# A decoder layer on one core: softplus by batch, narrower bias products, decays in SBUF, and four PSUM banks for row maxima

## The diff under test

The softplus goes batch by batch: batch 0 ahead of the loop, batches 1 to 3 in the first 30 steps of the loop, one of its ten operations in each step, on half as many elements as before. The constant bias beyond the clipping distance is subtracted from the tables, for each tile of 128 queries, so a bias product takes 192 of 256 key columns, or three of four blocks of 64 queries; the fillers that keep TensorE busy (`keep_warm`) read the same smaller table. The decays `dA` go from PSUM banks 4 and 5 to the first four tiles of `rows_s` in SBUF, and these banks join the ring of row maxima. The third parts of the second half of q and k move from VectorE to GpSimd, the zeroing of the first tiles of `rows_s` moves behind the loop, and the early loads of expert weights start two groups later.

```diff
@@ -44,6 +44,7 @@
 QB = P // 2
+BAND = P + QB
 EXPERTS, DFF = 4, 1024
@@ -83,7 +84,7 @@
         flip2 = sb("flip2", [P, QB], F16)
-        hank_hi = sb("hank_hi", [P, KT, SEQ], F16)
+        hank_hi = sb("hank_hi", [P, KT, BAND], F16)
@@ -240,7 +241,7 @@
         ps = stack.enter_context(nc.psum_tensor("ps", [P, 8, HALF], F32))
-        dA = [ps[:, 4 + i, :].rearrange("p (k l) -> p k l", k=KT) for i in range(2)]
+        dA = [rows_s[:, KT * i:KT * (i + 1), :] for i in range(2)]
@@ -340,6 +341,7 @@
         N_SSM = 8 * 16
+        SOFT_STEPS = len(LOG1P) + 1
@@ -364,7 +366,16 @@
+        LOOP_BANKS = (0, 1, 4, 5)
         H_BANK = 1
+
+        def far_a(qt):
+
+
+            return hankel[:, qt, SEQ - 1:SEQ] if qt == 0 else hankel[:, qt, 0:1]
+
+        def far_b(qt):
+            return hankel2[:, SEQ // QB - 1, SEQ - 1:SEQ] if qt == 0 else hankel2[:, 0, 0:1]
@@ -530,7 +541,7 @@
                     sp.wait_ge(part_out[1], 16 * 12)
-                if slot == 2 * QUADS:
+                if slot == 2 * QUADS + 2:
                     sp.wait_ge(dtu_ready, BATCH)
@@ -544,7 +555,7 @@
                     load_stack(b + 2, 1)
-                if b >= 2 and qd % 2 == 0 and early:
+                if slot >= 2 * QUADS + 2 and qd % 2 == 0 and early:
                     load_gate_up(*early.pop(0))
@@ -583,7 +594,7 @@
             pool.wait_ge(pe_fill, FILL["v3"] + 1)
-            link(g.memset(rows_s[:, :, :], 0.0))
+            link(g.memset(rows_s[:, 2 * KT:SLOTS, :], 0.0))
@@ -619,16 +630,19 @@
             def weigh_input(b):
-                pool.wait_ge(dt_ready, b // 2 + 1)
+                pool.wait_ge(dt_ready, b + 1)
                 cols = slice(b * SEQ, (b + 1) * SEQ)
                 g.tensor_tensor(dtu[:, :, cols], dts[:, :, cols], u[:, :, cols], ALU.mult).then_inc(dtu_ready, 1)
                 pool.wait_ge(dtu_ready, b + 1)
+            for n in range(2):
+                pool.wait_ge(part_ready[n][1], 2)
+                g.tensor_tensor(parts[n][2][:, :, HALF:TOK], rest[n], parts[n][1][:, :, HALF:TOK],
+                                ALU.subtract).then_inc(part_ready[n][2], 1)
             weigh_input(0)
             pool.wait_ge(scan_in, 1)
             inject(0)
             inject(1)
-            weigh_input(1)
@@ -663,12 +677,15 @@
                     routing_constants()
-                if m in (STATES + 6, STATES + 9):
-                    weigh_input(2 + (m > STATES + 6))
+                if m % SOFT_STEPS == 2 and 0 < m // SOFT_STEPS < BATCH:
+                    weigh_input(m // SOFT_STEPS)
                 if m + 2 < STATES * BATCH:
                     inject(m + 2)
                 if not on_vector(m):
                     weigh_state(m)
+
+            pool.wait_ge(scanned, STATES * BATCH)
+            link(g.memset(rows_s[:, 0:2 * KT, :], 0.0))
@@ -826,7 +843,7 @@
                 for _ in range(count):
-                    mm(ps[:, bank, :], flip[:, :], hank_hi[:, :, :].rearrange("p q k -> p (q k)"), start=True,
+                    mm(ps[:, bank, 0:KT * BAND], flip[:, :], hank_hi[:, :, :].rearrange("p q k -> p (q k)"), start=True,
                        stop=True)
@@ -869,8 +886,8 @@
             def bias_a(bank, b, pair, qt):
-                mm(ps[:, bank, :].rearrange("p (h k) -> p h k", h=2), flip[:, :],
-                   hank_hi[:, qt:qt + 1, :].broadcast_to([P, 2, SEQ]), start=False, stop=True,
+                mm(ps[:, bank, :].rearrange("p (h k) -> p h k", h=2)[:, :, QB * qt:QB * qt + BAND], flip[:, :],
+                   hank_hi[:, qt:qt + 1, :].broadcast_to([P, 2, BAND]), start=False, stop=True,
                    skip_group_check=True).then_inc(turned, 1)
@@ -897,7 +914,7 @@
                 view = ps[:, bank, :].rearrange("p (h q) -> p h q", h=2)
-                for c in range(SEQ // QB):
+                for c in range(kt, kt + BAND // QB):
                     last = mm(view[:, :, c * QB:(c + 1) * QB],
@@ -1004,6 +1021,7 @@
             keep_warm(9)
+            turns.banks = LOOP_BANKS
             pe.wait_ge(ones_in, 64)
@@ -1014,7 +1032,7 @@
                     if (b, qd) == (BATCH - 1, 4):
-                        turns.banks = (0,)
+                        turns.banks = (0, 4, 5)
                     for i in range(4):
@@ -1348,9 +1366,9 @@
-            def third_part(n, hf):
-                dve.wait_ge(part_ready[n][1], hf + 1)
-                v.tensor_tensor(parts[n][2][:, :, half(hf)], rest[n], parts[n][1][:, :, half(hf)],
+            def third_part(n):
+                dve.wait_ge(part_ready[n][1], 1)
+                v.tensor_tensor(parts[n][2][:, :, half(0)], rest[n], parts[n][1][:, :, half(0)],
                                 ALU.subtract).then_inc(part_ready[n][2], 1)
@@ -1371,17 +1389,17 @@
-            def softplus(hf, step):
-
-                poly, e = ta[:, :, half(hf)], spt[:, :, half(hf)]
+            def softplus(b, step):
+                cols = slice(b * SEQ, (b + 1) * SEQ)
+                poly, e = ta[:, :, cols], spt[:, :, cols]
                 if step == 0:
-                    dve.wait_ge(sp_exp, hf + 1)
+                    dve.wait_ge(sp_exp, b // 2 + 1)
                     link(v.tensor_scalar_mul(poly, e, LOG1P[-1]))
                 elif step < len(LOG1P):
                     link(v.scalar_tensor_tensor(out=poly, in0=poly, scalar=LOG1P[-1 - step], in1=e, op0=ALU.add,
                                                 op1=ALU.mult))
                 else:
-                    link(v.tensor_tensor(dts[:, :, half(hf)], dts[:, :, half(hf)], poly, ALU.add))
+                    link(v.tensor_tensor(dts[:, :, cols], dts[:, :, cols], poly, ALU.add))
                     dve.sem_inc(dt_ready, 1)
@@ -1406,12 +1424,12 @@
             v.tensor_copy(xpT, bank[:, DM:DM + KT * XR].rearrange("p (k r) -> p k r", k=KT)).then_inc(dve_evac, 1)
-            third_part(0, 0)
+            third_part(0)
             dve.wait_ge(ld_ssm, N_SSM)
             v.tensor_scalar_mul(cw, cw, 0.5)
             link(v.tensor_scalar_mul(cb, cb, 0.5))
             conv(0, 0)
-            third_part(1, 0)
+            third_part(1)
             conv(1, 0)
@@ -1419,9 +1437,15 @@
             dve.wait_ge(hank_in, 64)
-            v.tensor_copy(hank_hi[:, :, :], hankel)
-            link(v.tensor_copy(hank2[:, :, :], hankel2))
-            link(v.tensor_tensor(hank2[QB:P, :, :], hankel2[QB:P, :, :], hank2[QB:P, :, :], ALU.subtract))
+            for qt in range(KT):
+                v.tensor_scalar(hank_hi[:, qt, :], hankel[:, qt, QB * qt:QB * qt + BAND], far_a(qt), None, ALU.subtract)
+            for qt in range(KT):
+                two = slice(2 * (1 - qt), 2 * (1 - qt) + 2)
+                link(v.tensor_scalar(hank2[:, two, :], hankel2[:, two, :], far_b(qt), None, ALU.subtract))
+            for qt in range(KT):
+                two = slice(2 * (1 - qt), 2 * (1 - qt) + 2)
+                link(v.scalar_tensor_tensor(out=hank2[QB:P, two, :], in0=hankel2[QB:P, two, :], scalar=far_b(qt)[QB:P, :],
+                                            in1=hank2[QB:P, two, :], op0=ALU.subtract, op1=ALU.subtract))
             dve.sem_inc(hank_ready, 1)
@@ -1547,8 +1571,8 @@
             dve.wait_ge(ld_route, 32)
-            chores = [lambda n=n: third_part(n, 1) for n in range(2)] + [lambda k=k: put_u(k, 1) for k in range(KT)] + \
-                     [lambda step=step: softplus(0, step) for step in range(len(LOG1P) + 1)]
+            chores = [lambda k=k: put_u(k, 1) for k in range(KT)] + \
+                     [lambda step=step: softplus(0, step) for step in range(SOFT_STEPS)]
             for n, unit in enumerate(A_UNITS[0, -1]):
@@ -1565,18 +1589,19 @@
             dve.sem_inc(scan_in, 1)
+            turns.banks = LOOP_BANKS
             for b in range(BATCH):
                 for qd in range(QUADS):
                     if (b, qd) == (BATCH - 1, 4):
-                        turns.banks = (0,)
+                        turns.banks = (0, 4, 5)
                     for i in range(4):
                         m = 2 * (QUADS * b + qd) + i // 2
                         for unit in quarter(A_UNITS[b, qd], i):
                             maxima(*unit)
                         if i % 2 == 0:
                             scan(m)
-                        elif b == 0 and 2 <= qd <= 6:
-                            softplus(1, 2 * (qd - 2) + i // 2)
+                        elif m < SOFT_STEPS * (BATCH - 1):
+                            softplus(1 + m // SOFT_STEPS, m % SOFT_STEPS)
                         if b and (qd, i) == (1, 1):
                             put_y(b - 1)
                         if b >= 2 and (qd, i) == (1, 2):
```

## The computation

```python
# attention: 32 heads of 8; the bias depends on k - q, clipped to -63..63
rel = clip(pos[None, :] - pos[:, None] + 63, 0, 126)
scores = einsum('bhqd,bhkd->bhqk', q, k) / sqrt(8) + rel_pos[rel].mean(-1)
x = layernorm(x + (softmax(scores) @ v) @ wo.T)
# state-space block: 256 channels, 16 states, 256 positions
u = silu(conv1d(in_proj(ctx)) + conv_b)
dt_low, Bm, Cm = split(x_proj(u))
d = softplus(dt_proj(dt_low) + dt_proj_b)
A = -exp(A_log)
for t in range(256):
    state = state * exp(d[t] * A) + (d[t] * u[t]) * B[t]
    y[t] = sum_n state * C[t]
x = layernorm(x + (y + D * u) * silu(x))
# feed-forward: 4 experts of width 1024, each token goes to its best one
x = layernorm(x + top_w * expert[top_idx](x))
```

## Where the time went without the edit

| | us |
|---|---|
| median of 3 runs (lowest, highest) | 500.29 (497.85, 501.47) |
| the profiled execution, its span | 497.18, 495.2 |
| TensorE busy in the span | 444.8 (90%) |
| VectorE busy | 324.0 (65%) |
| GpSimd busy | 222.6 (45%) |
| ScalarE busy | 199.6 (40%) |
| window 95 to 115: VectorE, TensorE, GpSimd busy of 20 | 19.62, 16.79, 15.33 |
| window 220 to 250: VectorE, TensorE, GpSimd busy of 30 | 24.56, 28.89, 23.66 |

### One profiled run, no edit

How to read it: one execution, slowest core, us unless ns; L and a number is a source line. 1 busy time by engine, 2 the same in 40 slices (tenths; PEclk the granted TensorE clock), 3 DMA queues, 4 the chain that set the end, 5 groups by cost and what they waited for, 6 DMA issues and landing times.

```text
span 495.2 us, 8238 instructions
## 1 busy us (share of the span) xinstructions
PE 444.8 (90%) x2779; PEld 223.3 (45%) x2780; DVE 324.0 (65%) x621; ACT 199.6 (40%) x392; POOL 222.6 (45%) x239
## 2 busy tenths in 40 slices
PE   5899958977999999999999998878899999999993
PEld 3445223332344444444444443533446666666652
DVE  2696898999987788867887766467303333343344
ACT  2564407534554575645755567111011111221120
POOL 2000109978886789855998489000450111111001
PEclk9989966989999999999999999979799999999998
DMA  8799961262182633932445210493110000000000
GB/s 229 128 246 146 261 230 44 86 108 86 45 150 87 101 91 100 218 112 104 154 171 170 65 45 1 171 357 109 35 51 0 11 15 8 11 11 11 11 2 8
DMA packets 39367, 49.39 MB, mean 100 GB/s; under 512 B 4664, under 2 KB 32673, under 8 KB 39334
## 3 DMA queue, kind: packets, MB, share of 16 engines
q1 hardware_dynamic: 36322, 46.65, 36.1%
q0 software_dynamic: 1056, 2.10, 1.3%
q10 hardware_dynamic: 1956, 0.21, 0.4%
HBM read 40.72 MB, written 8.91 MB: 100 GB/s over the span
## 4 chain that ended last, share of the span: by engine, by line
PE 71%; DVE 18%; issue 4%; POOL 3%; ACT 2%; DMA 1%; POOLq 0%; SPq 0%; DVEq 0%
PE ps L1086 15%; PE ps L841 9%; PE ps L1102 8%; PE ps L872 6%; PE ps L868 6%; PE ps L914 5%; PE ps L901 4%; DVE arena L1381 4%; DVE arena L1397 4%; PE ps L741 3%; DVE arena L1440 3%; PE ps L1094 2%; PE ps L754 1%; PE ps L945 1%; PE ps L953 1%
## 5 line engine op out<-in xcount | busy, mean ns | idle before, releaser
L1262 ACT ACTIVATE arena<-ps 128x512 f32<-128x512 f32 x128 | 76.1, 595 | 98.0 <-PE ps L901 97.9
L1397 DVE TENSOR_REDUCE arena<-ps 128x2 f32<-128x512 f32 x128 | 86.7, 686 | 26.7 <-PE ps L872 24.4
L619 POOL TENSOR_TENSOR arena<-arena 128x512 f32<-128x512 f32 x60 | 76.7, 1278 | 38.3 <-DVE arena L1440 38.3
L613 POOL TENSOR_TENSOR arena<-arena 128x512 f32<-128x512 f32 x64 | 90.1, 1408 | 0.3
L1086 PE MATMUL ps<-arena 128*128 x176 | 77.5, 593 | 0.6 <-ACT arena L1288 0.6
L1440 DVE TENSOR_TENSOR_SCAN arena<-ps,arena 128x512 f32<-128x512 f32 x60 | 72.8, 1213 | 2.3 <-ACT ps L1225 1.2
L841 PE MATMUL ps<-arena,identf 128*128 128x512 f32 x128 | 68.5, 625 | 0.0
L1225 ACT ACTIVATE ps<-arena 128x255 f32<-128x255 f32 x128 | 60.4, 473 | 11.3 <-DVEq L1567 11.3
L868 PE MATMUL ps<-arena 48*128 48x256 bf16 x256 | 50.7, 279 | 12.9 <-issue 4.7
L1665 DVE TENSOR_TENSOR arena<-arena,ps 128x1024 f32<-128x1024 f32 x11 | 13.4, 1220 | 66.1 <-ACT arena L1292 66.1
L872 PE MATMUL ps<-hank_hi,flip 128*128 128x512 f16 x128 | 51.2, 400 | 0.0
(11 more groups left out here) (200 smaller groups left out, 535.8 us busy)
## 6 DMA issues: line engine op xcount, KB each, us to landing
arena<-bc_d SPq DMA_DIRECT2D x32, 512.0 KB, 4.2
arena<-in_L_ffn_Wg SPq DMA_DIRECT2D x8, 512.0 KB, 5.8
arena<-in_L_ffn_Wu SPq DMA_DIRECT2D x8, 512.0 KB, 5.7
arena<-in_L_ffn_Wd SPq DMA_DIRECT2D x4, 1024.0 KB, 11.3
arena<-kp_d SPq DMA_DIRECT2D x8, 384.0 KB, 7.7
arena<-qp_d SPq DMA_DIRECT2D x8, 384.0 KB, 9.9
qp_d<-arena SPq DMA_DIRECT2D x4, 384.0 KB, 9.8
kp_d<-arena SPq DMA_DIRECT2D x4, 384.0 KB, 9.7
```

What stands on the lines that cost most here:

```text
L613: g.tensor_tensor(dBu[m % 3], dtu[:, :, b * SEQ:(b + 1) * SEQ], over_k(bcr[c % BC_RING][:, m % 2, 0, :]), ALU.mult).then_inc(dbu_ready, 1)
L619: g.tensor_tensor(h, h, over_k(bcr[m // 2 % BC_RING][:, m % 2, 1, :]), ALU.mult).then_inc(hc_ready, 1)
L1262: A(prob[2 * (slot % 2) + kt][:, pr * HALF:(pr + 1) * HALF], ps[:, 2 + n % 2, :], ACT.Exp).then_inc(p_ready, 1)
L1397: v.tensor_reduce(negm[b % 2][:, qt, 2 * pair:2 * pair + 2], ps[:, bank, :].rearrange("p (h k) -> p h k", h=2), axis=AX.X, op=ALU.max).the ...
```

## A guess before measuring

The prediction took a state step to be bound by one scan and two GpSimd products in series, as both exclude each other. Sum: 500.3 + 25 (21 and 4 in the loop) - 8 = 517 us, range 488 to 528.

## Timing with the edit

New time over old: 1.0557, so slower.

| | before | after |
|---|---|---|
| median (10 runs each, lowest to highest), us | 500.58 (497.14 to 504.69) | 527.94 (525.8 to 528.91) |
| ratio, 95% interval | | 1.0557 (1.0528 to 1.0586) |
| span of the profiled execution, us | 495.2 | 524.0 |
| busy: TensorE, VectorE, GpSimd, us | 444.8, 324.0, 222.6 | 444.7, 357.5, 265.9 |

The kernel became slower by 5.6%. VectorE shows 33.5 us and GpSimd 43.3 us more busy time, while TensorE shows the same although its products are narrower; the clock it was granted, over the whole span, fell from 0.959 to 0.917 of full speed.

What follows compares the result with a forecast made beforehand.

Steps and rivals of the forecast that it cites:

- the scan would join the exclusion: State loop: with two SBUF operands the scan and GpSimd's products exclude each other; a step takes 3.75 us, say 3.85.
- The strongest way to the other side: State loop: scan too slow per element to collide, TensorE's relief shows; about 487 us. Chance of a faster kernel: 0.23.
- The first 30 steps: First 30 state steps, each with a half-size softplus step (0.62 us): about 4.4 us each, 30 x 0.7 = +21 us.
- The steps behind that: Steps 31 to 56: 26 x 0.15 = +4 us; the last eight, with lighter GpSimd work, change little.
- The 8 us taken off for the start and the end: Ahead of the loop -4 to -6 us, at the end 1 us gain at most; the sum takes off 8.
- The start of the loop: Ahead of the loop: halved softplus and subtractions moved to GpSimd shorten VectorE, stores and row-maximum transfers also gate; -4 to -6 us.
- Behind the loop: After the state steps: the end gains 1 us at most, the expert phase is untouched.
- TensorE's relief: State loop: narrower bias products save at most 0.4 us of a 3.70 us step; some 0.25 us over 48 steps if showing.

## Afterwards

### Why the prediction had the mechanism right and the size too small

The forecast was 517 us (488 to 528), 16.7 us more than before; 527.94 us were measured, 27.4 us more. The main cause of the slowdown is the move of the decays to SBUF. With it the scan on VectorE reads two SBUF operands, and GpSimd's products read SBUF too; the two then take turns instead of overlapping. Two kernels with the rest of the change and two banks for the row maxima, which differ in that move alone, took 507.28 us with the decays in PSUM and 535.09 us with them in SBUF. The kernel before with that one move took 531.53 us, 6.15% more than without it (interval 5.3 to 7.0%); the full change took 5.6% more. In the three profiled kernels with the decays in PSUM a scan into SBUF took 1211 to 1225 ns, in the three with them in SBUF 1208 to 2316 ns.

- **That the scan would join the exclusion** was inferred before the result from the softplus step, the only VectorE operation in the loop that read two SBUF operands (1.24 us ahead of the loop, 1928 ns beside GpSimd). That held. In the trace after, 37 of the 38 scans that took over 1.3 us were issued while a product ran, and these 37 ended 1.07 to 1.09 us behind it; 31 products that were issued while a scan ran ended 1.05 to 1.08 us behind the scan. This is what the Trainium skill says in "SBUF — State Buffer", Who interferes with whom: a VectorE instruction with two SBUF inputs contends with a GpSimd instruction that reads SBUF. By the Trainium skill's summary of the same page ("Summary: rules for kernel authors") the second one to issue blocks until the first finishes, and the trace agrees but for a small part: in one pair the times were 1.59 us for the scan and 2.19 us for the product, against 1.21 and 1.27 alone, and 1.08 and 1.07 us behind the end of the first are 0.13 and 0.20 us less than a full operation.
- **The strongest way to the other side**, that a scan is slow enough per element not to collide, fell with the same counts. Its price of 487 us is not borne out either: with all scans back at 1212 ns, and two banks for the row maxima, the rest of the change still took 507 us.
- **The first 30 steps** were put at +21 us and measured +18.1. That the term came out near is partly luck, as it was a sum with parts of both signs: in a row of kernels that add one part at a time, narrow bias products gave 1.5 us, the softplus by batch with GpSimd's subtractions and the remaining edits cost 11.5, the decays 10.7, and the further banks gave 2.6. The forecast had the softplus step at 0.62 us, half of a whole one; it took 1316 ns against 1928 ns for a whole one, with thirty of them in place of ten, in a stretch where VectorE was already busy 39.1 of 40 us (95 to 135 us of the kernel before). That this is what the 11.5 us are is argued from these numbers; the softplus was not run apart.
- **The steps behind that are one of the two terms that failed.** A step was priced as one scan and two GpSimd products in series, 3.75 us, 3.85 with hand-over, which made +4 us up to step 56 and nothing for the rest. Steps 30 to 62 took 127.5 us, 3.98 each, against 118.4, 3.70 each: +9.1, and the end of the loop +1.7 more, so 10.8 us in place of 4. The three operations alone need less than the sum has: where GpSimd does nothing but products, one product by C starts at 238.68 us and the next at 242.06 us, 3.38 us a step. What the sum left out is the rest of GpSimd's program, the scaling and gate products of each batch. Between steps 30 and 62, from one turn of the gated rows on TensorE to the other, GpSimd spent 95.8 us on the products of the steps and 25.0 us on its other instructions, and stood idle for 6.7 us; in the kernel before these were 76.8, 16.2 and 25.5 us. The idle time that had room for the other instructions was used up: GpSimd was busy 30.00 of 30 us from 220 to 250 us. TensorE waited for its gate product 16.7 us in three waits, where it had waited 1.9; two of them, 6.8 and 6.2 us, lie in these steps.
- **The 8 us taken off for the start and the end are the other.** Their parts, 4 to 6 us at the start and at most 1 us at the end, make 5 to 7 us; no reason is given for the rest. Measured were 2.3 us less at the start and 2.2 us more at the end, nothing in sum.
- **The start of the loop** was put 4 to 6 us earlier and came 2.3 us earlier. In the chain after, what ends last there is no VectorE work but the transfer of row maxima, 6.70 us from 64.99 us on, which the shorter softplus does not shorten. The prediction named that gate and still counted most of the saving.
- **Behind the loop** 1 us of gain was allowed at most and the expert phase taken as untouched; it took 2.2 us longer. Most of that is one group: the sixteen products that open the expert phase took 8.84 us with a granted clock of 0.81, where they took 7.14 us at 1.00 in the kernel before. They took 8.78 to 9.67 us in all four other kernels too, also with the narrow products alone and with the decays alone, so which part of the change does it stays open.
- **TensorE's relief** was bounded at 0.4 us a step; it stood in the way to the other side and not in the sum. The narrow products alone, in the kernel before, took 494.96 us (1.06% less, interval 0.1 to 2.1%) and gave 4.0 us over 32 steps, 0.13 us a step, in the one execution profiled. The bound was far too wide for a gain: a product went from 390 to 341 ns in the loop, not to three quarters.

Measured stage by stage: -2.3 + 18.1 + 9.1 + 1.7 + 2.2 = +28.8 us of span. Against the forecast of +21, +4 and -8 the first 30 steps were 2.9 us too dear, the steps behind them 6.8 us and the start and end 7.9 us too cheap.

### What to carry to other kernels

Before an operand of VectorE moves from PSUM to SBUF, count how many SBUF inputs it leaves the operation with: an operation with one PSUM and one SBUF input ran beside GpSimd at no cost here, and with two SBUF inputs it took turns with it. Price such a move by adding up everything in both programs that would have to take turns, not only the operations of one step, and ask which engine waits in order behind the one that falls back. Cutting a VectorE operation in two and moving the halves beside GpSimd's work can cost more time than the whole one (two of 1316 ns here against one of 1928 ns), so look at its duration in that stretch and not at its duration alone.

### What the runs showed of the hardware

TensorE lost more than its waits: its granted clock fell in the stretches in which it stood still for GpSimd. By windows (us; busy us of TensorE, of its weight loads, VectorE, ScalarE and GpSimd, each with its instructions; then the granted clock, DMA share and GB/s), the kernel after:

```profile
190.00:220.00 30.00, 24.68 (x176) 9.73 (x180) 24.69 (x32) 15.58 (x34) 27.93 (x24) 0.77 0.32 75
220.00:250.00 30.00, 28.40 (x244) 13.54 (x232) 28.50 (x45) 16.61 (x36) 30.00 (x19) 1.00 0.39 120
250.00:280.00 30.00, 23.23 (x195) 9.69 (x194) 21.58 (x29) 15.41 (x33) 26.62 (x29) 0.83 0.41 141
```

The kernel before:

```profile
190.00:220.00 30.00, 28.59 (x244) 13.49 (x241) 23.84 (x38) 16.63 (x37) 22.37 (x25) 1.00 0.60 144
...
250.00:280.00 30.00, 28.59 (x246) 13.19 (x239) 23.77 (x40) 17.00 (x38) 22.76 (x25) 1.00 0.45 149
```

After the waits for the gate product of 3.7 and 6.8 us in these windows, four transposes took 1.12 us, at a granted clock of 0.50 (the lower level, 1.2 of 2.4 GHz), instead of the 0.66 us at 1.00 that they took in the kernel before. The clock also stood lower in stretches without such a wait (0.80 from 135 to 160 us, where the kernel before had 1.00). How much of the 28.8 us this clock makes was not measured apart.

The turn-taking does not go by the size of GpSimd's operation. Its operation on 128x2 elements that opens the scaling of a batch took 1.02 to 1.20 us in the four places in the kernel after where a scan was running at its start, ending with that scan, and 0.22 and 0.24 us in the two where none was. In the kernel before it took 0.22 us even beside a scan, which had its decays in PSUM.
